# A fused decoder layer on one core: row-maximum pieces of the attention spread over three PSUM banks and moved to other slots

## The edit

The pieces no longer stand in pairs at places given per tile. For each of the three runs there is now a list of slots for each head, counted over the whole run, and a list of banks: in the first run the pieces go round `mx[0]`, `mx[1]` and `av`, in the second round `mx[0]` and `mx[1]`, in the third round `mx[0]`, `mx[1]` and `misc`. A piece waits for the maximum that last read its own bank. The wait for a free `st` bank now stands at the tile's first score product, so that a piece ahead of it does not wait for it. The third and fourth quarter of the division by the softmax sums come after piece 15 and not after piece 16. The number of products, maxima and exponentials is the same.

```diff
 RUNS = (range(0, 5), range(5, 9), range(9, KT))
 HIGH, LOW_QUERY, LOW_KEY, MAXIMA = range(4)
 VALUES = (range(0, 3), range(3, 9), range(9, KT))
-PIECE_AT = {1: (0, 1), 2: (0, 2), 3: (0, 2), 4: (0, 2), 5: (0, 0), 6: (1, 3), 7: (1, 4), 8: (1, 4),
-            9: (0, 1), 10: (0, 1), 11: (0, 2), 12: (0, 2)}
+PIECE_SLOTS = (((6, 9, 15, 22), (4, 13, 14, 20)),
+               ((0, 5, 9, 12), (0, 7, 15, 17)),
+               ((2, 4, 8, 12), (0, 5, 8, 17)))
+PIECE_BANKS = (("mx0", "mx1", "av", "mx0", "mx1", "av", "mx0", "mx1"),
+               ("mx0", "mx1", "mx0", "mx1", "mx0", "mx1", "mx0", "mx1"),
+               ("mx0", "mx1", "misc", "mx0", "mx1", "misc", "mx0", "mx1"))
+LATE_BANKS = ("mx0", "mx1")
 SHORT = 8
 LATE_PAIR = 10
 SEEDED = (5, 6, 9, 10)
 SEEDS_AFTER = {4: (5, 6), 8: (9, 10)}
-DIVIDE_AFTER = (8, 8, 16, 16)
+DIVIDE_AFTER = (8, 8, 15, 15)
 SEEN = {3: 4, 5: 6, 7: 8, 9: 10, 11: 12}
 NORM_AFTER = 8
 RING = 8
+def score_products(run):
+    return [(t, part) for t in run for part in range(3 if t in SEEDED else 4)]
+def piece_heads():
+    order = []
+    for slots in PIECE_SLOTS:
+        order += [h for slot in range(max(max(row) for row in slots) + 1) for h in range(2) if slot in slots[h]]
+    return tuple(order) + (0, 1)
+PIECE_HEAD = piece_heads()
+PIECE_BANK = sum(PIECE_BANKS, ()) + LATE_BANKS
+LAST_IN_AV = max(n for n in range(PIECES) if PIECE_BANK[n] == "av") + 1
+LAST_IN_MISC = max(n for n in range(PIECES) if PIECE_BANK[n] == "misc") + 1
 def at_least(engine, semaphore, count):
...
         av = ctx.enter_context(nc.psum_tensor("av", [P, QC], F32))
         misc = ctx.enter_context(nc.psum_tensor("misc", [P, QC], F32))
         mx = [ctx.enter_context(nc.psum_tensor(f"mx{i}", [P, QC], F32)) for i in range(2)]
+        piece_banks = {"mx0": mx[0], "mx1": mx[1], "av": av, "misc": misc}
         d_wo, d_x1Tc, d_x1c, d_x2 = sem("d_wo"), sem("d_x1Tc"), sem("d_x1c"), sem("d_x2")
         p_q, a_hi, v_lo = sem("p_q"), sem("a_hi"), sem("v_lo")
...
         def piece_of(n):
-            k = (n - 1) // 2
+            k = PIECE_HEAD[:n - 1].count(PIECE_HEAD[n - 1])
             whole = len(MC) - 1
             if k == SHORT:
                 return None, whole
...
             def piece_maximum(F, n):
                 i, j = piece_of(n)
-                h, kn = (n - 1) % 2, MC[j][1]
+                h, kn, bank = PIECE_HEAD[n - 1], MC[j][1], piece_banks[PIECE_BANK[n - 1]]
                 dve.wait_ge(p_mx, (F - 1) * PIECES + n)
                 if i is None:
                     dve.tensor_reduce(mxp[:, F % 2, h * QT:(h + 1) * QT, j],
-                                      mx[h][:, 0:QT * kn].rearrange("p (i n) -> p i n", i=QT), AX.X, ALU.max).then_inc(v_mx, 1)
+                                      bank[:, 0:QT * kn].rearrange("p (i n) -> p i n", i=QT), AX.X, ALU.max).then_inc(v_mx, 1)
                 else:
-                    dve.tensor_reduce(mxp[:, F % 2, h * QT + i, j:j + 1], mx[h][:, 0:kn], AX.X, ALU.max).then_inc(v_mx, 1)
+                    dve.tensor_reduce(mxp[:, F % 2, h * QT + i, j:j + 1], bank[:, 0:kn], AX.X, ALU.max).then_inc(v_mx, 1)
             def all_maxima(F):
                 dve.wait_ge(v_mx, F * PIECES)
...
             def piece(F, n):
                 i, j = piece_of(n)
-                h, (k0, kn) = (n - 1) % 2, MC[j]
+                h, (k0, kn), bank = PIECE_HEAD[n - 1], MC[j], PIECE_BANK[n - 1]
                 rows = slice(DH * h, DH * h + DH)
+                c, p = divmod(F - 1, PAIRS)
                 if n == 1:
                     pe.wait_ge(a_hi, F)
-                    c, p = divmod(F - 1, PAIRS)
+                before = [k for k in range(1, n) if PIECE_BANK[k - 1] == bank]
+                if before:
+                    pe.wait_ge(v_mx, (F - 1) * PIECES + before[-1])
+                elif bank == "mx0":
                     if p == 1 and c > 0:
                         pe.wait_ge(v_r, c * QT)
-                if n <= 2:
-                    at_least(pe, v_mx, (F - 2) * PIECES + PIECES - 2 + n)
-                if n > 2:
-                    pe.wait_ge(v_mx, (F - 1) * PIECES + n - 2)
+                elif bank == "mx1":
+                    pe.wait_ge(v_mT, F)
+                elif bank == "av":
+                    at_least(pe, a_av, F - 1)
+                else:
+                    pe.wait_ge(v_lo, F)
+                    at_least(pe, v_o, (F - 1) * DIVS)
                 for a, q in enumerate(range(QT) if i is None else (i,)):
-                    mm = pe.matmul(mx[h][:, a * kn:(a + 1) * kn], Q_hi[F % 2][rows, q * P:(q + 1) * P],
+                    mm = pe.matmul(piece_banks[bank][:, a * kn:(a + 1) * kn], Q_hi[F % 2][rows, q * P:(q + 1) * P],
                                    K_hi[rows, F % PAIRS, k0:k0 + kn], start=True, stop=True)
                 mm.then_inc(p_mx, 1)
...
                 if part == last:
                     mm.then_inc(p_qk, 1)
-            def tile(S, t, first_piece):
-                parts = 3 if t in SEEDED else 4
+            def place_free(S, t):
                 if t in SEEDED:
                     pe.wait_ge(a_seed, S * len(SEEDED) + SEEDED.index(t) + 1)
                 else:
                     at_least(pe, a_probs, S * KT + t - 1)
-                for slot in range(parts if first_piece is None else parts + 1):
+            def scores(S, r, first_piece):
+                products = score_products(RUNS[r])
+                slots = PIECE_SLOTS[r] if first_piece is not None else ((), ())
+                given, n = [0, 0], first_piece
+                for slot in range(len(products) + len(slots[0])):
                     for h in range(2):
-                        if first_piece is None or slot < PIECE_AT[t][h]:
-                            score(S, t, slot, h)
-                        elif slot == PIECE_AT[t][h]:
-                            piece(S + 1, first_piece + h)
-                        else:
-                            score(S, t, slot - 1, h)
+                        if slot in slots[h]:
+                            piece(S + 1, n)
+                            n += 1
+                            continue
+                        t, part = products[given[h]]
+                        if part == HIGH and given[1 - h] <= given[h]:
+                            place_free(S, t)
+                        score(S, t, part, h)
+                        given[h] += 1
             def values(S, t):
                 g, r, p = S * KT + t, rows_of(t), S % PAIRS
                 pe.wait_ge(a_probs, g + 1)
-                if t == 0:
-                    at_least(pe, a_av, S)
+                if t == 0 and S < STEPS - 1:
+                    pe.wait_ge(v_mx, S * PIECES + LAST_IN_AV)
+                elif t == 0:
+                    pe.wait_ge(a_av, S)
                 for h in range(2):
                     mm = pe.matmul(av[h * DH:(h + 1) * DH, :], V[0:r, t, (2 * p + h) * DH:(2 * p + h + 1) * DH],
                                    probs[0:r, place(S, t), h * QC:(h + 1) * QC], start=(t == 0), stop=(t == KT - 1))
...
                 if half == 0:
                     pe.wait_ge(d_wo, 16)
+                    pe.wait_ge(v_mx, (c + 1) * PAIRS * PIECES + LAST_IN_MISC)
                     pe.wait_ge(v_o, (c + 1) * PAIRS * DIVS)
                 else:
                     pe.wait_ge(v_mx, ((c + 1) * PAIRS + 1) * PIECES)
...
                     if ahead:
                         q_proj(S + 1)
                 n = 1
-                for run, given in zip(RUNS, VALUES):
-                    for t in run:
-                        tile(S, t, n if ahead and t in PIECE_AT else None)
-                        n += 2 if t in PIECE_AT else 0
-                    if run is RUNS[0] and S > 0:
+                for r in range(len(RUNS)):
+                    scores(S, r, n if ahead else None)
+                    n += len(PIECE_BANKS[r])
+                    if r == 0 and S > 0:
                         sums(S - 1)
-                    if run is RUNS[-1] and p == 0 and c > 0:
+                    if r == len(RUNS) - 1 and p == 0 and c > 0:
                         output(c - 1, 0)
-                    for t in given:
+                    for t in VALUES[r]:
                         if t == LATE_PAIR and ahead:
                             piece(S + 1, n)
                             piece(S + 1, n + 1)
```

## What the kernel has to compute

```python
q = (x @ Wq).reshape(b, n, HEADS, DIM_HEAD).transpose(0, 2, 1, 3)
k = (context @ Wk).reshape(b, m, HEADS, DIM_HEAD).transpose(0, 2, 1, 3)
v = (context @ Wv).reshape(b, m, HEADS, DIM_HEAD).transpose(0, 2, 1, 3)
scores = jnp.einsum('bhnd,bhmd->bhnm', q, k) * scale
attn = jax.nn.softmax(scores, axis=-1)
out = jnp.einsum('bhnm,bhmd->bhnd', attn, v)
return out.transpose(0, 2, 1, 3).reshape(b, n, HIDDEN) @ Wo + bo
```

## The kernel as it stood

| what | value |
|---|---|
| median of 3 timed runs | 873.17 us (872.11 to 873.54) |
| span of the profiled execution | 871.8 us |
| TensorE matmul busy | 846.5 us, 97% |
| VectorE busy | 572.2 us, 66% |
| GpSimd busy | 562.6 us, 65% |
| ScalarE busy | 422.9 us, 49% |
| TensorE's share of the chain that ended last | 86% |
| mean granted TensorE clock | 0.993 of full speed |

### Profiler output for the unedited kernel

How to read it: one execution, slowest core, us unless ns; L and a number is a source line. 1 busy time by engine, 2 the same in 40 slices (tenths; PEclk the granted TensorE clock), 3 DMA queues, 4 the chain that set the end, 5 groups by cost and what they waited for, 6 DMA issues and landing times.

```text
span 871.8 us, 12762 instructions
## 1 busy us (share of the span) xinstructions
PE 846.5 (97%) x4670; PEld 497.9 (57%) x4670; DVE 572.2 (66%) x1149; ACT 422.9 (49%) x574; POOL 562.6 (65%) x366
## 2 busy tenths in 40 slices
PE   9998999999999999999999999999999999999994
PEld 4654545545556555555455456454478898885441
DVE  4798857667767677666677675775877845335553
ACT  3254456546545666453665563665555223323332
POOL 0354299898896898896988896989310063433444
PEclk9999999999999999999999999999999999999997
DMA  9213400100000300000110000103289111484420
GB/s 271 73 48 97 143 5 26 50 1 26 26 1 26 95 5 26 26 1 27 50 49 26 23 4 26 49 26 112 89 196 371 61 49 49 151 278 128 126 75 19
DMA packets 61309, 63.77 MB, mean 73 GB/s; under 512 B 4024, under 2 KB 51904, under 8 KB 61248
## 3 DMA queue, kind: packets, MB, share of 16 engines
q1 hardware_dynamic: 55008, 54.81, 20.1%
q0 software_dynamic: 2688, 6.31, 2.0%
q10 hardware_dynamic: 3552, 1.84, 0.7%
HBM read 44.83 MB, written 19.16 MB: 73 GB/s over the span
## 4 chain that ended last, share of the span: by engine, by line
PE 86%; DVE 9%; ACT 2%; issue 1%; POOL 1%; POOLq 0%; DVEq 0%
PE av L874 21%; PE st L847 19%; PE mx L832 9%; PE bg L1488 4%; PE bu L1488 4%; PE bt L1497 4%; PE bgu L1777 3%; ACT probs L665 2%; PE misc L813 2%; PE misc L891 2%; PE bank_a L399 2%; PE bank_a L424 2%; PE bgu L1774 1%; PE br L1497 1%; PE mx L905 1%
## 5 line engine op out<-in xcount | busy, mean ns | idle before, releaser
L643 POOL TENSOR_TENSOR accG<-accG,probs 128x1024 f32<-128x1024 f32 (+1 forms) x170 | 404.6, 2380 | 31.1 <-ACT probs L665 14.3
L665 ACT ACTIVATE probs<-st 128x1024 f32<-128x1024 f32 (+1 forms) x208 | 212.4, 1025 | 137.0 <-PE st L847 135.1
L718 DVE TENSOR_REDUCE mxp<-mx 128x1 f32<-128x512 f32 x360 | 233.0, 686 | 36.4 <-PE mx L832 30.6
L874 PE MATMUL av<-probs,V 128*64 128x512 f32 (+1 forms) x832 | 191.7, 598 | 0.0
L832 PE MATMUL mx<-K_hi,Q_hi 64*128 64x512 f32 (+1 forms) x480 | 156.7, 405 | 2.5 <-DVE mxp L718 0.6
L847 PE MATMUL st<-Q_hi,K_hi 64*128 64x512 f32 (+1 forms) x416 | 124.7, 436 | 1.3 <-ACT probs L665 1.3
L832 PEld LDWEIGHTS mx<-K_hi,Q_hi 64*128 64x128 f32 x480 | 72.0, 184 | 80.2 <-ACT probs L665 23.2
L874 PEld LDWEIGHTS av<-probs,V 128*64 128x64 f32 (+1 forms) x832 | 55.5, 136 | 105.7 <-issue 83.9
L847 PE MATMUL st<-Q_lo,K_hi 64*128 64x512 f32 (+1 forms) x416 | 113.0, 402 | 0.0
L847 PE MATMUL st<-Q_hi,K_lo 64*128 64x512 f32 (+1 forms) x416 | 97.4, 392 | 0.0
L733 DVE RECIPROCAL misc<-misc 128x128 f32<-128x128 f32 x64 | 61.4, 960 | 16.6 <-PE misc L891 16.6
(11 more groups left out here) (260 smaller groups left out, 1346.1 us busy)
## 6 DMA issues: line engine op xcount, KB each, us to landing
seed<-scratch_maxima SPq DMA_DIRECT2D x16, 512.0 KB, 3.8
w_gate_up<-in_gate_up SPq DMA_DIRECT2D x4, 2048.0 KB, 12.4
w_down<-in_down SPq DMA_DIRECT2D x2, 2048.0 KB, 9.8
scratch_sorted_x<-zero SPq DMA_DIRECT2D x6, 514.0 KB, 8.2
xs<-scratch_sorted_x SPq DMA_DIRECT2D x24, 128.5 KB, 2.8
scratch_base<-zero SPq DMA_DIRECT2D x6, 512.0 KB, 8.9
base<-scratch_base SPq DMA_DIRECT2D x24, 128.0 KB, 2.0
xring<-in_x SPq DMA_DIRECT2D x4, 512.0 KB, 9.1
```

Of the source, the lines that this page charges most:

```text
L643: pool.tensor_tensor(total[0:r], so_far[0:r], probs[0:r, place(S, t)], ALU.add).then_inc(g_add, 1)
L665: act.activation(probs[0:r, place(S, t)], st[g % 2][0:r, :], ACT.Exp, scale=DH ** -0.5).then_inc(a_probs, 1)
L718: dve.tensor_reduce(mxp[:, F % 2, h * QT + i, j:j + 1], mx[h][:, 0:kn], AX.X, ALU.max).then_inc(v_mx, 1)
L874: mm = pe.matmul(av[h * DH:(h + 1) * DH, :], V[0:r, t, (2 * p + h) * DH:(2 * p + h + 1) * DH], probs[0:r, place(S, t), h * QC:(h + 1) * QC ...
```

## On the chip

The edit saved 1.5% of the run time.

The changed kernel takes 860.28 us (859.35 to 860.70, 4 runs), against 873.10 us for the kernel before (872.11 to 873.54, 4 runs). The ratio is 0.9851, with a 95% interval of 0.9837 to 0.9865: 12.8 us less.

A forecast was written before the change was run, and what follows sets the result against it. TensorE was taken to bound the attention. Gains of 0.45 us (first run), 0.45 (third) and 0.15 (second) made about 1.05 us per step, about 16 us over fifteen steps: 857 us, range 849 to 867.

The forecast's parts named there:

- What bounds, and where the gain lies: Attention: TensorE bounds it, losing about 0.9 us in each of two runs; first and third gain 0.45 us each, over fifteen steps.
- The second run: Second run of tiles, 18 slots: keeps two banks and most of its loss of about 0.9 us; given 0.15 us gain.
- That the third bank brings the gain of the first and the third run, and that ScalarE's wait stays: First and third runs: third bank removes VectorE's wait, 0.45 us each; ScalarE's wait stays, about 0.25 us tile 2, 0.15 tile 4.
- The side on which the time could have been longer: Pieces in values' and sums' banks tie TensorE to VectorE's order, 0.4 us per step, 879 us; chance of slower 0.08.

## Afterwards

### Why the prediction was right in its time and wrong in its reason

**The main cause.** The gain of 12.8 us comes from TensorE's waits at the starts of tiles, and three parts of the change make it together. Pieces are independent of the exponential that a tile waits for; the new slots put them at the tiles' boundaries, the wait's new place lets them be issued while the exponential still runs, and the third bank gives them room there. The last step, which has no pieces, shows how far this goes: its first run takes 5.97 us (about 5.8 us but for one product that comes late in that step alone), since tiles 2 and 4 wait for ScalarE; with the eight pieces it takes 6.51 us in the kernel before and 6.08 us in the changed one. Each part was also taken out of the changed kernel singly: without the third bank it took 882.1 us, and with the slots of before 865.4 us, against 860.3 us for the change and 873.1 us for the kernel before. With the wait put ahead of the pieces it took 871.0 us, but about half of these 10.7 us is lost in the second run, where the kernel before does not have the wait ahead of that piece.

**What bounds, and where the gain lies: right.** The prediction said that TensorE bounds the attention and loses about 0.9 us in each run of tiles, that the first and third run would gain 0.45 us each, and that 15 steps multiply it. Averaged over 15 steps the first run fell from 6.51 to 6.08 us (0.43) and the third from 5.33 to 4.93 us (0.40). The whole gain reached the kernel's time: 15 steps times 0.86 us are 12.9 us, and 12.8 us were measured.

**The second run: over-sized.** It was given 0.15 us; it gained 0.03 us (5.01 to 4.98 us). It keeps two banks, and its slots are nearly those of before. Fifteen times the difference of 0.12 us is 1.8 us of the 3.3 us by which 857 us was too low.

**That the third bank brings the gain of the first and the third run, and that ScalarE's wait stays: wrong.** This is the step that failed. The prediction put 0.45 us in each of the two runs, 13.5 us in 15 steps, down to the bank, because VectorE's pace of 1.34 us per tile matched the spacing of the tiles, and put the wait's place and the slots at nothing. The third bank alone, with slots and wait as before, took 866.3 us: 6.8 us of the 12.8 us, 0.21 us in the first run and 0.25 us in the third. There it did what the prediction said of it: the wait for VectorE at tile 3 went, and those for ScalarE at tiles 2 and 4 stayed. With the wait moved alone (and the division earlier) the kernel took 869.0 us, a gain of 4.0 us. Both together took 865.4 us, a gain of 7.7 us and not 10.8 us, because they take away partly the same loss: in the kernel before, VectorE's maximum and ScalarE's exponential let a tile go at nearly the same time (336.30 and 336.26 for tile 4). The slots bring the last 5.1 us, by the very wait that the prediction took as fixed: without a piece among the products of tile 2, its exponential starts 3.61 us after the start of the first run and not 3.80 us, and tile 4, which waits for it, starts without a wait. The bank was priced too high and the rest at nothing, and the two errors nearly cancelled: that the time came out close is in good part luck.

**The side on which the time could have been longer: not taken.** The prediction feared that pieces in the banks of the values and of the softmax sums tie TensorE to VectorE, at 879 us. In the changed kernel VectorE idles for 0.45 us within the first run, waiting for a piece, and the first product with `V` starts 0.91 us after the softmax sums, as in the kernel before (330.25 and 331.16; before, 337.85 and 338.76). A wait for VectorE did cost that much in another way: with two banks in the changed slots a piece started 0.95 us after the one ahead of it, waiting for a maximum, and the kernel took 882.1 us.

The Trainium skill, "TensorEngine Tiling (Array Packing)", section "PSUM Bottleneck", says that tiling speeds up TensorE but not the evacuation of PSUM. The trace fits this: a slot of two products takes 0.23 us, and VectorE takes 0.67 us for each piece; no run here leaves the tiling out. The Trainium skill, "Perfetto Trace Analysis", section "Identifying Performance Opportunities", says that the same gap repeating on the engine that should be saturated can mean that SBUF or PSUM has too little room for the next tile. The runs agree in part: one PSUM bank more took away 6.8 us alone, and the rest came with another order and no further bank.

### What to carry to other kernels

When two waits let an engine go at nearly the same time, price each by a run that takes away that one alone: the gains of a third bank and of a later wait were 6.8 and 4.0 us alone and 7.7 us together. TensorE's products started here in the order in which the program has them: pieces behind a tile's wait started only with the tile. So put a wait directly ahead of the first instruction that needs it, and put independent work at the places where the wait falls; the place of that work also sets when the other engine can start. A schedule made for extra buffers is to be tested without them: here the same slots lost 9 us against the kernel before when one bank was missing.

### What the runs showed of the hardware

A wait cost more here than its length. After a wait the first two slots start 0.33 to 0.34 us apart, where later ones start 0.23 us apart: in the changed kernel tile 2, which waits for an exponential, starts at 326.55 and its next slot at 326.89. The first two slots of a run show the same (324.20, 324.54, then 324.78). So a tile's start with a wait loses about 0.1 us beside the wait itself; what causes this 0.1 us was not separated here.
